# Eight-core decoder layers: the first weight load split over two DMA queues, and a bias product moved ahead of the transposes

## The edit

It does five things. The bias row becomes the sync queue's first load and x its second. The weights of queries and keys (half of the first weight load) are loaded from ScalarE's queue with a semaphore of their own; the other half goes fourth on the sync queue. The norm weights become columns of the constants and their own load goes away. The bias product of queries and keys of tile 0 stands ahead of the transposes of x, the one of tile 1 behind the weight product of tile 0. The matmuls on zeros at the start go from 18 to 12.

```diff
-    'start': 18, ('stacks', 0): 6, ...
+    'start': 12, ('stacks', 0): 6, ...
@@ sync queue
+            sp.dma_start(R[0:1, b0[0]:b0[1]], rows[:, b0[0]:b0[1]]).then_inc(sig["bias_in"], 16)
             sp.dma_start(XIN[:], x).then_inc(sig["x_in"], 16)
-            load_w(0)
-            sp.dma_start(R[0:1, b0[0]:b0[1]], rows[:, b0[0]:b0[1]]).then_inc(sig["bias_in"], 16)
             sp.dma_start(CST[:], cst).then_inc(sig["cst_in"], 16)
-            sp.dma_start(R[:, nw[0]:nw[1]], rows[:, nw[0]:nw[1]].to_broadcast([P, nw[1] - nw[0]])).then_inc(sig["rows_in0"], 16)
+            sp.dma_start(W[:, 2 * D:4 * D], w[:, 2 * D:4 * D]).then_inc(sig["w_in0"], 16)
             sp.dma_start(CTX[:], ctx).then_inc(sig["ctx_in"], 16)
@@ TensorE
+            pe.wait_ge(sig["pool_set"], 2)
+            pe.wait_ge(sig["bias_in"], 16)
+            def bias0(o, a, b):
+                b0 = R_AT["b0"][0]
+                mm(o, ones[0:1, :], R[0:1, b0 + a:b0 + b], start=True, stop=False)
+            def project0(t, o, a, b, loaded):
+                pe.wait_ge(sig[loaded], 16)
+                pe.wait_ge(sig["xT"], t + 1)
+                mm(o, XT[:, tile(t)], weight("qkv0")[:, a:b], start=False, stop=True).then_inc(sig["qkv_ps"], 1)
+            bias0(bank(2, 0, 2 * D), 0, 2 * D)
             for t in range(NT):
                 transpose_tile(XIN, t, "xT_ps", "x_in", 16)
-            pe.wait_ge(sig["pool_set"], 2)
-            pe.wait_ge(sig["bias_in"], 16)
             def queries_keys0(t):
-                project0(t, bank(2 + t, 0, 2 * D), 0, 2 * D)
+                project0(t, bank(2 + t, 0, 2 * D), 0, 2 * D, "w_in0_first")
             def values0(t):
-                project0(t, bank(7, t * P, P), 2 * D, 3 * D)
+                bias0(bank(7, t * P, P), 2 * D, 3 * D)
+                project0(t, bank(7, t * P, P), 2 * D, 3 * D, "w_in0")
             queries_keys0(0)
+            bias0(bank(3, 0, 2 * D), 0, 2 * D)
             queries_keys0(1)
             values0(0)
@@ ScalarE, ahead of its first activation
+            act.dma_start(W[:, 0:2 * D], w[:, 0:2 * D]).then_inc(sig["w_in0_first"], 16)
@@ VectorE
                 dve.wait_ge(sig["cst_in"], 16)
-                dve.wait_ge(sig["rows_in0"], 16)
-                ... row(nw) ...
+                ... const(nw) ...
```

More of the change, by code:

```diff
@@ L109 @@
 FILL = {
-    'start': 18, ('stacks', 0): 6, ('stacks', 1): 1, (0, 0, 0): 14, (0, 0, 1): 8, (0, 0, 5): 8,
+    'start': 12, ('stacks', 0): 6, ('stacks', 1): 1, (0, 0, 0): 14, (0, 0, 1): 8, (0, 0, 5): 8,
     ('ffn', 1): 6, ('ffn', 2): 24, ('window', 0): 8, ('window', 1): 6, ('window', 2): 6, ('window', 3): 8, ('first_row', 0): 14, ('to_wide', 0): 2, ('to_wide', 1): 30,
@@ L149 @@
 W_AT, W_ALL = spans(W_COLS)
-R_LOADS = ([("b0", 384), ("nw", DH), ("nws", DH)], [("bv1", 128), ("bo1", 128), ("cb", HID), ("gates", 256)])
+R_LOADS = ([("b0", 384)], [("bv1", 128), ("bo1", 128), ("cb", HID), ("gates", 256)])
 R_COLS = [c for load in R_LOADS for c in load]
@@ L153 @@
 C_COLS = [("cos", NT * DH), ("sin", NT * DH), ("head", HG), ("one", 1),
-          ("latm", NLH), ("idx", NE), ("tri", P)]
+          ("latm", NLH), ("idx", NE), ("nw", DH), ("nws", DH), ("tri", P)]
 C_AT, C_ALL = spans(C_COLS)
@@ L413, in load_rows @@
                 sp.dma_start(R[:, a:b], rows[:, a:b].to_broadcast([P, b - a])).then_inc(sig[f"rows_in{n}"], 16)
+            b0 = R_AT["b0"]
+            sp.dma_start(R[0:1, b0[0]:b0[1]], rows[:, b0[0]:b0[1]]).then_inc(sig["bias_in"], 16)
             sp.dma_start(XIN[:], x).then_inc(sig["x_in"], 16)
-            load_w(0)
-            b0, nw = R_AT["b0"], (R_AT["nw"][0], R_AT["nws"][1])
-            sp.dma_start(R[0:1, b0[0]:b0[1]], rows[:, b0[0]:b0[1]]).then_inc(sig["bias_in"], 16)
             sp.dma_start(CST[:], cst).then_inc(sig["cst_in"], 16)
-            sp.dma_start(R[:, nw[0]:nw[1]], rows[:, nw[0]:nw[1]].to_broadcast([P, nw[1] - nw[0]])).then_inc(sig["rows_in0"], 16)
+            sp.dma_start(W[:, 2 * D:4 * D], w[:, 2 * D:4 * D]).then_inc(sig["w_in0"], 16)
             sp.dma_start(CTX[:], ctx).then_inc(sig["ctx_in"], 16)
@@ L1889, in scaled_angles @@
                 dve.wait_ge(sig["cst_in"], 16)
-                dve.wait_ge(sig["rows_in0"], 16)
                 for dst, src, nw in ((cosw, "cos", "nw"), (sinw, "sin", "nws")):
                     v.tensor_tensor(dst[:], const(src).rearrange("p (t e) -> p t e", t=NT),
-                                    row(nw).unsqueeze(1).to_broadcast([P, NT, DH]), ALU.mult).then_inc(*did())
+                                    const(nw).unsqueeze(1).to_broadcast([P, NT, DH]), ALU.mult).then_inc(*did())
             def scaled(t):
@@ L2446 @@
     bias_rows = dict(
-        b0=np.concatenate([g["L0_attn_bq"], g["L0_attn_bk"], g["L0_attn_bv"]]), nw=nw, nws=nw.reshape(4, 2)[:, ::-1].reshape(8),
+        b0=np.concatenate([g["L0_attn_bq"], g["L0_attn_bk"], g["L0_attn_bv"]]),
         bv1=g["L0_xattn_bv"], bo1=g["L0_xattn_bo"], cb=g["L0_ffn_conv_b"],
@@ L2463 @@
         tri=p[:, None] <= p[None, :],
+        nw=np.broadcast_to(nw, (P, DH)), nws=np.broadcast_to(nw.reshape(4, 2)[:, ::-1].reshape(8), (P, DH)),
     )
```

## What the kernel has to compute

```python
q = x @ Wq.T + bq; k = x @ Wk.T + bk; v = x @ Wv.T + bv     # x is 256 x 128, 16 heads of 8
q = rmsnorm(q) * norm_w; k = rmsnorm(k) * norm_w            # per head
q = q * cos + rotate(q) * sin; k = k * cos + rotate(k) * sin
```

## Where the time went without the edit

| | before |
|---|---|
| median of 3 runs | 188.31 us (187.76 to 188.38) |
| profiled execution | 189.12 us, span 187.4 us on its slowest core |
| spans of the 8 cores | 185.1 to 187.4 us |
| mean granted TensorE clock of the cores | 0.984 to 1.000 |
| busy on the slowest core | TensorE 89%, VectorE 73%, ScalarE 54%, GpSimd 49% |
| chain that ended last | TensorE 68%, VectorE 17%, ScalarE 7%, issue 3%, DMA 2% |
| slowest core from 28 to 33 us | TensorE busy 5.00 us at a granted clock of 0.67 |

### Its profile

One profiled execution on the slowest core, in us unless ns is written; L12 is line 12 of the kernel. 1 busy time (PEld: TensorE's weight loads), 2 busy tenths in 40 slices (PEclk: granted clock), 3 DMA queues, 4 the chain that ended last, 5 costly groups with the idle time before them and its releaser, 6 DMA issues.

```text
span 187.4 us, 4373 instructions; the slowest of 8 cores (185.1 to 187.4 us)
## 1 busy us (share of the span) xinstructions
PE 167.6 (89%) x1635; PEld 105.5 (56%) x1635; DVE 137.0 (73%) x356; ACT 100.3 (54%) x229; POOL 92.6 (49%) x131
## 2 busy tenths in 40 slices
PE   5998969887899969999998887999999999998990
PEld 4468657453664547755886633444444556653580
DVE  7578763729887977787667895788988876859804
ACT  3047885351583274592834468687668743036620
POOL 8915831699821902000002516978777879038302
PEclk9999996999999999999999999999999999999997
DMA  5899999200000000000000000000000000000000
GB/s 104 206 223 284 360 334 349 83 5 0 3 3 0 0 0 5 0 0 3 0 3 3 0 0 0 3 2 0 0 5 0 0 0 3 0 0 2 3 0 28
DMA packets 2182, 9.45 MB, mean 50 GB/s; under 512 B 369, under 2 KB 882, under 8 KB 1906
## 3 DMA queue, kind: packets, MB, share of 16 engines
q1 hardware_dynamic: 2162, 9.18, 16.7%
HBM read 9.05 MB, written 0.13 MB: 49 GB/s over the span
## 4 chain that ended last, share of the span: by engine, by line
PE 68%; DVE 17%; ACT 7%; issue 3%; DMA 2%; POOL 2%; SPq 0%; POOLq 0%; ACTq 0%; DVEq 0%
PE PS L972 7%; PE PS L962 4%; PE PS L563 4%; PE PS L523 4%; PE PS L478 3%; PE PS L963 3%; DVE NMP L1837 2%; PE PS L572 2%; PE PS L987 2%; PE PS L1098 2%; PE PS L494 2%; DVE NMW L2247 2%; PE PS L684 2%; PE PS L944 2%; PE PS L687 2%
## 5 line engine op out<-in xcount | busy, mean ns | idle before, releaser
L2247 DVE TENSOR_REDUCE NMW<-PS 128x1 f16<-128x512 f32 x32 | 20.7, 687 | 6.2 <-PE PS L944 5.6
L1227 ACT ACTIVATE AREA<-PS,LN_LIFT 128x512 f32<-128x512 f32 (+1 forms) x24 | 14.5, 631 | 18.1 <-PE PS L527 10.9
L1455 ACT ACTIVATE AREA<-PS,LN_LIFT 128x512 f32<-128x512 f32 x32 | 20.2, 683 | 6.7 <-PE PS L963 3.7
L1717 POOL TENSOR_TENSOR VP<-VP,AREA 128x512 f32<-128x512 f32 x16 | 20.3, 1271 | 6.0 <-ACT AREA L1455 5.2
L1837 DVE TENSOR_REDUCE NMP<-PS 128x4 f16<-128x512 f32 (+2 forms) x24 | 14.4, 626 | 4.7 <-PE PS L495 4.6
L1573 POOL TENSOR_TENSOR SM<-SM,powm 128x1 f32<-128x1 f32 (+1 forms) x11 | 6.6, 600 | 20.8 <-DVE SM L1778 20.8
L1572 POOL TENSOR_TENSOR SM<-SM,powm 128x1 f32<-128x1 f32 x2 | 1.1, 548 | 30.4 <-DVE SM L1778 30.4
L972 PE MATMUL PS<-AREA,VX 128*64 128x256 f32 x128 | 15.5, 385 | 0.0
L2263 DVE RECIPROCAL V<-PS 128x256 f32<-128x256 f32 x8 | 14.1, 1758 | 1.1 <-PE PS L981 0.8
L1713 POOL TENSOR_TENSOR VP<-AREA 128x512 f32<-128x512 f32 x8 | 10.1, 1266 | 7.7 <-ACT AREA L1455 7.6
L962 PE MATMUL PS<-AREA,KHL 128*128 128x512 f16 x32 | 12.3, 385 | 1.7 <-ACT AREA L1448 1.7
(11 more groups left out here) (379 smaller groups left out, 434.8 us busy)
## 6 DMA issues: line engine op xcount, KB each, us to landing
W<-in_w SPq DMA_DIRECT2D x1, 3460.0 KB, 27.5
W<-in_w SPq DMA_DIRECT2D x1, 1888.0 KB, 18.1
AREA<-in_convrows SPq DMA_DIRECT2D x1, 768.0 KB, 12.6
AREA<-in_w SPq DMA_DIRECT2D x1, 512.0 KB, 8.2
R<-in_rows SPq DMA_DIRECT2D x1, 512.0 KB, 9.6
W<-in_w SPq DMA_DIRECT2D x1, 416.0 KB, 13.4
W<-in_w SPq DMA_DIRECT2D x1, 283.0 KB, 27.5
W<-in_w SPq DMA_DIRECT2D x1, 259.0 KB, 7.5
```

What stands on the lines that cost most here:

```text
L1227: f(PN[:, n % RING, 0:HG * nq], bank(4 + n % 2, 0, HG * nq), func, scale=scale, bias=bias).then_inc(*did("p"))
L1455: f(PX[:, c % 2, kt, :], bank(3 + (NK * c + kt) % 2), ACT.Exp, scale=float(XD) ** -0.5, bias=LN_LIFT[:]).then_inc(*did("px"))
L1717: g_.tensor_tensor(XS[:, c % 2], XS[:, c % 2], PX[:, c % 2, kt], ALU.add).then_inc(*did("xadd" if kt == NK - 1 else None))
L2247: v.tensor_reduce(NMW[:, c, m:m + 1], bank(1 + n % 2 if n else 3), AX.X, ALU.max, negate=True).then_inc(*did("xmax"))
```

## Expected

TensorE was taken to set the pace where the change acts; starting the first weight product earlier, without the bias wait and product ahead of it, gains 0.7 us: 188.31 minus 0.7 is 187.6 us, range 186.5 to 188.6.

## Measured

The edit hardly moved the run time (-0.37%).

The changed kernel takes 187.33 us (median of 22 runs, 187.26 to 188.87), the one before 188.29 us (22 runs, 187.73 to 189.19). The ratio is 0.9963 with a 95% interval of 0.9949 to 0.9977. That is 0.70 us or 0.37% less (0.43 to 0.96 us), and 0.96 us by the medians.

What follows compares the result with a forecast made beforehand.

Steps and rivals of the forecast that it cites:

- What TensorE waits for: Start, tile 0: TensorE stands until 5.11 us for the bias row, then spends 1.19 us on its product; weight product at 6.30.
- the sum: Start: bias product ends at 4.5 to 5.2 us, two transposes 0.66, weight product at 5.2 to 5.9; gain likeliest 0.7.
- The landings: First loads: bias row issued at 0.8 us lands at 3.3 to 4.0; x, issued second, at about 4.3 instead of 3.9.
- The weights: Start: query and key weights, 128 KB from a second queue, should be there by 4.6 us.
- The step that failed: Start: the norm weights and the shorter row of zeros matmuls save nothing on the path.
- The size: Whole kernel: gain of 0.4 to 1.1 us, likeliest 0.7, from an earlier first weight product, expected to be carried.
- The rival: Fewer start matmuls make TensorE's faster pace come one or two microseconds later, or a dip longer: 189.3 us; slower, 0.15.

## Afterwards

### Why the time fell by 0.7 us, and how the prediction fared

**The cause.** The kernel is faster because every core now begins the first weight product at 5.08 to 5.10 us, where before it began between 5.25 and 6.43 us by core, as x, the bias row and the weights happened to land. From this product to the first stacks TensorE has hardly a gap (0.14 us on the core shown; on five of the eight cores the chain runs there through VectorE's work on the queries and keys, which ends at the same time), and what the start gains is kept to the end where nothing else comes between: one core reached the stacks at 12.04 before and 10.79 after (1.25 us) and its span went from 186.2 to 184.9 (1.3); another gained only 0.17 (10.97 to 10.80), and its span 0.2 (185.1 to 184.9). The time is that of the slowest core, so what counts is that the late starts are gone. Over the recorded spans of single cores the best is 184.9 us before and after alike, and the mean went from 185.76 (49 runs) to 185.25 (22 runs), but the slowest core of a run went from 186.6 to 185.6 us as a median: it was at 186.0 or more in all 49 runs before, and at 185.7 or less in 13 of 22 after.

Three things are needed for it together: the bias product ahead of the transposes, with its row as the first load; the weights of queries and keys in a load of their own, issued early; and the shorter row of zeros. With any one of them undone, no gain over the kernel before is left that can be told from zero: 187.87 us with the product behind the transposes again (ratio 0.9992, 0.9973 to 1.001), 188.1 us with one weight load again (1.0012, 0.9991 to 1.0033), 187.82 us with 18 matmuls on zeros again (0.9992, 0.9972 to 1.0012).

**What TensorE waits for, held on the core that was read.** The prediction said that TensorE stands for the bias row and then pays 1.19 us for its product, and that moving both out of the way is carried to the end. The trace shows this on two cores of eight. On the others x, the weights or the row of zeros set the start, and they had less to gain (0.17 to 0.79 us).

**What the sum left out: the copy.** The prediction let the weight product begin as soon as both tiles of x are turned, 0.66 us behind the bias product. Before, ScalarE's copy of the turned tile ran while TensorE waited for the bias row or worked on its product, and cost nothing. With the product ahead, nothing covers it: from the end of the bias product at 4.22 to the weight product at 5.08 are 0.86 us, made of one turn (0.42), the copy (0.28) and the gaps around it (0.16). With the landings that the prediction took, these 0.86 us would have put the weight product at 5.4 to 6.1 as an estimate, and not at 5.2 to 5.9.

**The landings, half held.** The prediction had the bias row land at 3.3 to 4.0 us, from 2.5 to 3.2 us for a load; the three loads that it read had taken 3.0 to 3.6, and none of them less. As the first load the row had landed by 3.0, when the product began: at most 2.2 us after its issue at 0.8. As the third load, behind 384 KB of x and weights, the same 1.5 KB took 3.26 and 3.40 us on the two cores that waited for it, and 2.07 to 3.95 us over the eight cores of the kernel in which only the product was moved ahead. x was to land at about 4.3; issued second it landed at 3.35 to 4.00. The Trainium skill ("DMA: Bandwidth & Descriptors", section on queues, rings and completion order) has the semaphore's increment of a load land only after all earlier writes of the same DMA engine, so that a small load can be held up by what its engines still have to write for the loads ahead. That does not mean that it lands with them: on one core the bias row landed at 4.00 us and the 256 KB ahead of it at 5.7, on another at 5.66 and 5.8. Which DMA engines carried the row no run here shows, so that the rule is the reason for the late landings is not shown. The earlier landing is why the first weight product began at 5.08 and not at 5.2 to 5.9.

**The weights, held, but as a condition.** They were said to be there by 4.6; issued at 0.8 they took 2.2 to 2.8 us by core. The prediction took this as free. With all first weights in one load of 256 KB again, six of eight cores waited for it, the latest until 6.16 us, and the kernel took 188.1 us: the gain was gone.

**The step that failed.** The prediction said that the norm weights and the shorter row of zeros save nothing on the path. The row of zeros is on the path. Once the bias row lands by 3.0 us, it is the zeros that hold back the product: with 18 of them again the weight product began at 5.63 in place of 5.08 on all cores, and the kernel took 187.82 us. No run had fewer than 12; GpSimd finishes the row of ones, the product's other operand, at 2.76 us, so an estimate from this trace is that fewer would bring at most 0.2 us. The norm weights' load is at its edge: put back, it held VectorE up on two cores by 0.37 and 0.56 us (187.54 us in all, which the intervals do not tell from the changed kernel).

**The size, in part luck.** The sum of 0.7 us came from one core of one execution, on which the weight product moved by 1.21 us (6.30 to 5.09), more than the range of 0.4 to 1.1 that it gave. That the total still fits is because the slowest core of eight gains less than that core did: four cores had been within 0.4 us of the new start, and a median run's slowest core is set by other things as well. Two of these can be named. One is a dip of TensorE's clock. One core before ran at a granted clock of 0.50 from 28 to 30 us and 0.67 from 30 to 32: the same step of the chain was 0.62 us later than on the slowest core after when this stretch began (28.51 against 27.89) and 1.77 at its end (31.40 against 29.63). These 1.15 us are most of the 1.9 us between the two profiled spans. The runs don't tie the dip to the change: a core with a mean granted clock of 0.984 or 0.985, which this core had and none in the profiled execution after, is in 16 of 49 runs before and 7 of 22 after, always with a span of 186.2 us or more. Two more such cores were traced, in runs with one part undone, and show the same 0.50 from 28 to 30 us. The other is that three of the eight cores after lose 0.46 us at 17.5 us, which the last section tells.

**The rival, not seen.** The forecast of a slower kernel was that fewer matmuls at the start make the faster pace of TensorE come later, or a dip longer. The same eight matmuls of a score block began at 16.1 to 16.3 us after and took the slow 1.05 to 1.06 us on three cores and 0.61 to 0.94 on five; before they began at 16.2 to 17.5 and took 1.06 on six and 0.67 and 0.77 on two. The faster pace comes no later than before, and the six zeros matmuls put back brought nothing: a core with the dip is in 4 of its 10 runs.

**The parts don't add.** Against the changed kernel, the product put back cost 0.54 us, the single load 0.77 and the zeros 0.49 by the medians; together 1.80, against 0.96 for the whole change. The start is the latest of several chains, and undoing any one of them restores a late one.

### What to carry to other kernels

Read the start of every core, not of the slowest one alone: where loads decide it, the cores differ (here by 1.2 us), and a gain is what it does to the latest. At a start, find for each first operand the chain that ends last, and shorten all of them together: one part alone was worth nothing (the bias row first, 188.2 us, ratio 1.0009) or cost time (the product first, 189.53 us, 1.0035). A small load that others wait for goes ahead of the large ones, and filler work has to end when its first successor is ready. Where a product is moved ahead of a wait, ask what it used to cover: here a copy of 0.28 us came onto the path.

### What the runs showed of the hardware

The same kernel on cores that start alike, 10.79 us at the first stacks, ends at 185.5 on some and 184.9 on others. Most of the difference arises in one pair of instructions. Core 0, timeline from 17.3 us, VectorE and GpSimd:

```profile
17.36 0.69 DVE L1819 TENSOR_TENSOR AREA<-AREA,CST 128x512 f32<-128x512 f32 x1 [0.17 <-ACT AREA L1234]
...
17.45 1.10 POOL L1588 TENSOR_SCALAR_AFFINE_SELECT AREA<-AREA 128x512 f32<-128x512 f32 x1
```

Core 1, VectorE's same instruction in the timeline:

```profile
17.55 1.08 DVE L1819 TENSOR_TENSOR AREA<-AREA,CST 128x512 f32<-128x512 f32 x1 [0.35 <-ACT AREA L1234]
```

and GpSimd's in the chain of waits, with what it lets go:

```profile
17.50 0.60 POOL AREA L1588
18.10 0.04 issue
18.14 0.43 PE PS L562 x8
```

Whichever of the two starts first takes its normal time (0.69 or 0.60 us), and the other is held (1.10 or 1.08) and ends about 0.5 us behind it. VectorE came first on the three cores of 185.5 us, and GpSimd on the five of 184.9 or 185.0. The Trainium skill ("SBUF — State Buffer", section on the two separate sides) says that VectorE with two inputs from SBUF and a GpSimd instruction that reads SBUF share a port pair, which the first to start holds for its whole length; the trace agrees to within the 0.1 to 0.2 us by which the held one ends earlier than its full time behind the first. TensorE's next matmuls wait for GpSimd, so on core 0 they begin at 18.60 and on core 1 at 18.14. What decides is TensorE's pace just before: on core 0 eight matmuls took 0.61 us, ScalarE began 0.17 us earlier, VectorE came ahead of GpSimd, and the core with the faster TensorE ended 0.6 us later. The kernel with 18 matmuls on zeros shows the same two groups: VectorE came first on two cores, with spans of 186.0 and 186.1 us, and GpSimd on the other six, of which four took 185.4, one 185.6 and one, with the dip of the clock, 186.7. No run took this collision away, so its worth to the whole is open.
